# Keeping the narrow TensorE tiles of a fast-weight and attention kernel 128 wide

## The chip, the cores and the metric

The kernel runs on one core of a Trainium2 chip. The metric is the device time of one execution in microseconds (us). Three executions of the kernel before took 1216.61, 1216.76 and 1218.85 us, so its median is 1216.76 us. The profile is one further execution.

## The reference

The input x is 16 sequences of 256 tokens of width 128, in float32. Two blocks are applied one after the other.

The first block is a recurrent "fast weight" layer. It walks over the 16 sequences in order and carries four small parameters, W1 (32x128), b1 (32), W2 (128x32) and b2 (128). For each sequence it takes one gradient step on them and then applies the new ones:

```
xn = layernorm(x[n]);  z = xn @ t_k.T;  y = xn @ t_v.T
recon(p, z) = z + gelu(z @ W1.T + b1) @ W2.T + b2          # hidden width 32
p  = p - 0.001 * grad( mean((recon(p, z) - y)**2) )
x[n] = x[n] + recon(p, xn @ t_q.T)
```

The second block is one transformer layer on the result: layernorm, rmsnorm, a product with the weights of queries, keys and values (128x1536) plus a bias, rotary embedding, attention of 16 heads of width 64 with a window and a sink term, a projection plus a bias, rmsnorm, a gate of 32 experts plus a bias, the best 4 of them, and their feed-forward products, weighted and added.

## The kernel before, in words

Each engine runs its own program, and semaphores order them. There are three parts: `prepare` (first loads and constants), `layers` (everything up to the choice of experts) and `experts` (the expert products and the final sum). The change touches the first two.

`layers` is one software pipeline of 20 iterations n = 0 to 19. In iteration n five stages work on five different sequences: the fast-weight step on sequence F = n, its output and the first norm on O = n - 1, queries, keys and values on N = n - 2, attention on A = n - 3, and projection, second norm, gate and choice of experts on B = n - 4. All of them are alive from n = 4 to n = 15. An iteration has 12 slots u = 0 to 11, one for each attention unit. The order in every slot is written out by hand, once for each engine, and every engine works strictly in that order.

In a slot TensorE does: the scores of unit u + 2 (a mask product, L360 or L364, then the products of queries and keys, L361 or L366), in even slots one chunk of queries, keys and values (`qkv`, L527 to L542), the side stages that the table at L614 names, the products of unit u - 1 with the values (L393), in odd slots the transposes of the rotated chunk (L552), and the transposes of the probabilities of unit u (L377). The side stages with short names in the change are `a_products` (slot 2, L429 and L431), `z_rows` (slot 3, L440 and L443), `residual_cols` (slot 5, L453 and L455), `residual_rows` (slot 6, L464, L465, L467), `hidden_grad` (slot 7, L478), `output` (slot 8, L491, L492), `gradients` (slot 10, L503 to L509), and `project` and `gate`, which add a bias.

A bias is added by a TensorE product of its own, `bias` (L345): a tile of ones with 3 rows times the bias, which is held as three bfloat16 parts in the 3 rows of `bias3`. It stands ahead of the product that it belongs to and opens the sum in PSUM. It is used six times an iteration for the chunks (512 columns), twice for the projection (128 columns) and twice for the gate (32 columns).

VectorE does in slot u: the quotients of unit u (L662 to L668), the maxima of unit u + 2 (L679), in even slots the rotary products (L814 to L818) and then the small steps L686 and L689, and its side stages. The transposes L377 of a slot wait for the quotients of the same slot. ScalarE takes exponentials (L985) and copies PSUM out. GpSimd adds the two rotary products (L1120) and sends rows to the experts.

The fast-weight layer has one PSUM bank, `side_f`. Its inner tensors have the width that they need: `fast` is 128 x 64 (W1 and W2 side by side), `fast2` is 33 x 128 (W2 transposed and b2), `b1` 32 x 1, `aT` and `hT2` have 32 and 33 partitions, `h` has 33 columns per token tile and `da` has 32.

Of the kernel before, what the change touches and what calls it, by code (L numbers as in the profile page):

```python
# [100 lines left out]
def program(nc, a, out):  # L101
    with ExitStack() as ctx:
# [17 lines left out]
        m["bias3"] = sb("bias3_bf", [3, NB], BF16)  # L120
# [23 lines left out]
        for n in ("first_loaded", "x_loaded", "small_loaded", "attn_loaded", "moe_loaded", "tail_zeroed"):  # L144
            m[n] = ctx.enter_context(nc.semaphore(n))
# [9 lines left out]
FIRST_LOADS, X_LOADS, SMALL_LOADS, ATTN_LOADS, MOE_LOADS = 10, 2, 9, 5, 2  # L155
# [4 lines left out]
def loads(m):  # L160
# [29 lines left out]
    assert [len(v) for v in signals.values()] == [FIRST_LOADS, X_LOADS, SMALL_LOADS, ATTN_LOADS, MOE_LOADS]  # L190
# [29 lines left out]
def layers(m):  # L220
# [12 lines left out]
    with ExitStack() as ctx:  # L233
# [3 lines left out]
        def ps(name):  # L237
# [7 lines left out]
        aT, hT2 = sb("aT", [HID, 2, TOK]), sb("hT2", [HID + 1, 2, TOK])  # L245
        h, r, rT = sb("h", [P, TPS, HID + 1]), sb("r", [P, TPS, D]), sb("rT", [P, TOK])
        a_tok, expo, tanh, num, den, inv, cdf, apdf, da = (
            sb(n, [P, TPS, HID]) for n in "a_tok expo tanh num den inv cdf apdf da".split())
# [30 lines left out]
            "filled part constants bias_in ready stat0 rs0 xn xT_ps xT z_ps zT a_ps aT az_ps a_tok z expo gelu tanh slope apdf sloped "  # L279
# [61 lines left out]
        def _(pe):  # L341
            mm, tr = nc.tensor.matmul, nc.tensor.transpose

            def bias(dst, c0, c1):
                mm(dst, m["ones_bf"][0:3, :], m["bias3"][:, c0:c1], start=True, stop=False)  # L345
# [76 lines left out]
            def a_products(n, par):  # L422
# [5 lines left out]
                if live(F):  # L428
                    ins = mm(side_f[0:HID, 0:TOK], fast[:, 0:HID], zT[:, 0, :], start=True, stop=True)  # L429
                if live(O):  # L430
                    ins = mm(side_f[0:HID, TOK:], fast[:, 0:HID], zT[:, 1, :], start=True, stop=True)  # L431
                ins.then_inc(s["a_ps"], 1)

            def z_rows(n, par):
# [4 lines left out]
                for t in range(TPS):  # L439
                    mm(side_f[:, P + t * P:P + (t + 1) * P], xnT[:, par, t * P:(t + 1) * P], m["tkT"][:],  # L440
                       start=True, stop=True)
                for t in range(TPS):
                    ins = tr(side_f[:, t * HID:(t + 1) * HID], aT[:, 0, t * P:(t + 1) * P], ident[0:HID, 0:HID])  # L443
# [13 lines left out]
            def residual_rows(n, par):  # L457
# [4 lines left out]
                for t in range(TPS):  # L462
                    dst, tok = side_f[:, P + t * P:P + (t + 1) * P], slice(t * P, (t + 1) * P)
                    mm(dst, xnT[:, par, tok], dkvT[:], start=True, stop=False)  # L464
                    mm(dst, hT2[:, 0, tok], fast2[:], start=False, stop=True)  # L465
                for t in range(TPS):
                    ins = tr(side_f[:, t * (HID + 1):(t + 1) * (HID + 1)], hT2[:, 0, t * P:(t + 1) * P],  # L467
                             ident[0:HID + 1, 0:HID + 1])
                ins.then_inc(s["hr_ps"], 1)

            def hidden_grad(n, par):
# [5 lines left out]
                for t in range(TPS):  # L477
                    ins = mm(side_f[:, t * HID:(t + 1) * HID], rT[:, t * P:(t + 1) * P], fast[:, HID:],  # L478
                             start=True, stop=True)
# [15 lines left out]
            def gradients(n, par):  # L495
# [8 lines left out]
                for t in range(TPS):  # L504
                    mm(side_f[0:HID + 1, P:2 * P], h[:, t, :], r[:, t, :], start=(t == 0), stop=(t == TPS - 1))
                for t in range(TPS):
                    mm(side_f[:, 0:HID], z[:, t, :], da[:, t, :], start=(t == 0), stop=(t == TPS - 1))
                for t in range(TPS):
                    ins = mm(side_f[0:HID, 2 * P:2 * P + 1], da[:, t, :], h[:, t, HID:HID + 1],  # L509
# [137 lines left out]
            pe.wait_ge(m["first_loaded"], FIRST_LOADS * 16)  # L647
            pe.wait_ge(s["ready"], 4)
# [3 lines left out]
        def _(v):  # L652
# [51 lines left out]
            def a_bias(n, par):  # L704
# [6 lines left out]
                V.tensor_scalar(aT[:].rearrange("p a t -> p (a t)")[:, lo:hi], side_f[0:HID, lo:hi], b1[:], TINY,  # L711
                                ALU.add, ALU.add).then_inc(s["aT"], 1)

            def a_rows(n, par):
# [4 lines left out]
                V.tensor_copy(a_tok[:], tiles(side_f[:, 0:TPS * HID])).then_inc(s["a_tok"], 1)  # L719
                V.tensor_copy(z[:], tiles(side_f[:, P:P + TOK])).then_inc(s["z"], 1)  # L720
# [22 lines left out]
            def slope_cdf(n, par):  # L743
# [4 lines left out]
                V.tensor_copy(h[:], tiles(side_f[:, 0:TPS * (HID + 1)])).then_inc(s["h"], 1)  # L748
                V.tensor_copy(r[:], tiles(side_f[:, P:P + TOK])).then_inc(s["r"], 1)
# [6 lines left out]
            def hidden_grad(n, par):  # L756
# [5 lines left out]
                V.tensor_tensor(da[:], tiles(side_f[:, 0:TPS * HID]), cdf[:], ALU.mult).then_inc(s["da"], 1)  # L762
# [24 lines left out]
            def update(n, par):  # L787
# [808 lines left out]
```

## Time and profile before

| | us |
|---|---|
| median of 3 executions | 1216.76 |
| profiled execution | 1214.99 |
| its span, first to last instruction | 1213.2 |
| TensorE matmuls busy | 1050.1 (87%) |
| VectorE busy | 846.9 (70%) |
| ScalarE busy | 628.6 (52%) |
| GpSimd busy | 484.8 (40%) |
| attention starts (n = 3) | 95.3 |
| n = 4 to n = 15, twelve iterations with all stages | 141.3 to 792.4 |

Busy times of TensorE's matmuls are modelled and overlap one another, so for this engine the starts of the instructions say more than their durations. A row of the timeline gives the start, the duration of the merged run, the engine, the line, the operation, what is written from what, rows*columns of the array that the instruction uses, and the moving operand. A float32 product shows as two passes, so `x2` is one product. The idle time before a row, and what ended it, stand in brackets.

### The profile page before, as it was taken

How to read it: one execution, taken by the hardware profiler on the slowest of the kernel's cores; microseconds unless marked ns; L12 is line 12 of the kernel's file. 1: busy time of each engine (PE TensorE's matmuls, PEld its weight loads, DVE VectorE, ACT ScalarE, POOL GpSimd, SP SyncE). 2: the span in 40 equal slices, each digit the busy share in tenths (PEclk: the TensorE clock that was granted, in tenths of full speed). 3: DMA queues.
4: the chain of work that ended last, by engine and by line, in shares of the span. 5: the costliest groups of instructions: out<-in, count | busy, mean ns of one | idle time of the engine just before them, and what ended most of it. 6: DMA issues, size and time to landing. Idle time of an engine off the chain costs nothing. (4 is left out here: it accounts for less than half of the span.)

```text
span 1213.2 us, 21566 instructions
## 1 busy us (share of the span) xinstructions
PE 1050.1 (87%) x6356; PEld 708.2 (58%) x6356; DVE 846.9 (70%) x3025; ACT 628.6 (52%) x2211; POOL 484.8 (40%) x644
## 2 busy tenths in 40 slices
PE   4889999999999999999999999999997398788710
PEld 1545666666666666666666666655565287677610
DVE  3448888879797888879797888979884344333308
ACT  1027565656656565656656565666663155444400
POOL 2221214243433334243433334243332357777760
PEclk8699999999999999999999999999998599989955
DMA  5900000000000000000000000000055144444119
GB/s 138 263 22 1 2 1 15 6 20 1 20 1 21 11 11 17 4 20 2 20 4 18 11 10 21 1 21 3 18 209 203 55 119 131 133 110 110 53 53 341
DMA packets 65542, 67.29 MB, mean 55 GB/s; under 512 B 14962, under 2 KB 50707, under 8 KB 65427
## 3 DMA queue, kind: packets, MB, share of 16 engines
q1 hardware_dynamic: 51858, 44.13, 12.3%
q0 software_dynamic: 9216, 19.68, 4.7%
q10 hardware_dynamic: 4352, 2.10, 0.6%
q8 instruction: 53, 0.87, 0.3%
q14 instruction: 63, 0.51, 0.1%
HBM read 30.34 MB, written 35.52 MB: 54 GB/s over the span
## 5 line engine op out<-in xcount | busy, mean ns | idle before, releaser
L1120 POOL TENSOR_TENSOR l_t_cos<-l_t_cos,l_t_sin 128x512 f32<-128x512 f32 (+1 forms) x96 | 104.1, 1085 | 421.8 <-DVE l_t_sin L818 421.7
L985 ACT ACTIVATE l_prob<-l_score,l_nm 128x256 f32<-128x256 f32 (+1 forms) x512 | 213.2, 439 | 1.6 <-DVE l_nm L686 1.5
L996 ACT COPY l_probT<-l_turned 128x512 f32<-128x512 f32 x192 | 112.8, 588 | 144.3 <-PE l_turned L377 142.4
L1314 POOL DMA_INDIRECT expert_out<-e_yo,e_dest x160 | 153.2, 958 | 69.1 <-issue 36.6
L679 DVE TENSOR_REDUCE l_mx<-l_score 128x2 f32<-128x512 f32 (+1 forms) x192 | 131.7, 686 | 66.9 <-PE l_score L361 55.3
L96 POOL DMA_INDIRECT expert_rows<-h,slot x128 | 126.8, 991 | 47.5 <-issue 34.6
L668 DVE TENSOR_SCALAR l_prob<-l_prob,l_rec 128x256 f32<-128x256 f32 (+1 forms) x512 | 136.7, 319 | 6.8
L377 PE MATMUL l_turned<-ident_sb,l_prob 128*128 128x128 f32 x768 | 122.3, 282 | 21.2 <-DVE l_prob L668 19.8
L361 PE MATMUL l_score<-l_kpad,l_qT 128*128 128x512 f32 x256 | 130.7, 592 | 0.0
L393 PE MATMUL l_turned<-l_probT,l_vv 128*64 128x128 f32 x1536 | 126.8, 286 | 2.0 <-ACT l_probT L996 2.0
L393 PEld LDWEIGHTS l_turned<-l_probT,l_vv 128*64 128x64 f32 x1536 | 80.2, 136 | 65.8 <-ACT l_probT L996 35.1
L985 ACT ACTIVATION_READ_ACCUMULATOR l_prob<-l_score,l_nm 128x1 f32 x512 | 114.2, 223 | 0.0
L377 PEld LDWEIGHTS l_turned<-ident_sb,l_prob 128*128 128x128 f32 x768 | 83.3, 141 | 47.1 <-issue 47.1
L541 PE MATMUL l_side_q<-wqkv_sb,l_hT 128*128 128x512 f32 x186 | 105.6, 650 | 0.0
L689 DVE TENSOR_TENSOR l_es<-l_nm,negsink 128x2 f32<-128x2 f32 (+1 forms) x192 | 100.3, 522 | 6.6
L1455 ACT ACTIVATE e_yo<-e_p_y,e_mine 128x128 f32<-128x128 f32 x160 | 45.6, 368 | 85.1 <-DMA expert_out<-e_yo,e_dest 75.7
L1396 DVE COPY e_hidT<-e_p_h 128x512 f32<-128x512 f32 x40 | 27.7, 692 | 86.5 <-PE e_p_h L1522 84.8
L1512 PE MATMUL e_p_up<-wup_sb,e_xT 128*128 x320 | 83.0, 406 | 0.0
L814 DVE TENSOR_TENSOR l_t_cos<-l_side_q,rope_sb 128x512 f32<-128x512 f32 (+1 forms) x93 | 55.6, 598 | 32.2 <-PE l_side_q L541 32.2
L570 PE MATMUL l_side_g<-wproj_sb,l_yT 128*128 128x128 f32 x512 | 73.8, 288 | 0.0
L1531 PE MATMUL e_p_y<-wdown_sb,e_hidT 128*128 x320 | 47.0, 293 | 26.6 <-ACT e_yo L1455 23.8
L570 PEld LDWEIGHTS l_side_g<-wproj_sb,l_yT 128*128 128x128 f32 x512 | 65.3, 195 | 4.6 <-issue 1.0
(237 smaller groups left out, 2006.8 us busy)
## 6 DMA issues: line engine op xcount, KB each, us to landing
expert_rows<-zeros SPq DMA_DIRECT2D x32, 350.0 KB
e_xt<-expert_rows SPq DMA_DIRECT2D x160, 70.0 KB
e_rows<-expert_out SPq DMA_DIRECT2D x16, 512.0 KB, 5.8
wup_sb<-in_wup SPq DMA_DIRECT2D x1, 4096.0 KB, 14.7
expert_out<-e_yo,e_dest POOLq DMA_INDIRECT x160
expert_rows<-zeros SPq DMA_DIRECT2D x32, 70.0 KB, 2.4
expert_rows<-h,slot POOLq DMA_INDIRECT x128, 2.3
out_x<-e_res ACTq DMA_DIRECT2D x16, 128.0 KB, 5.7
```

Of the source, the lines that this page charges most:

```text
L96: m["nc"].gpsimd.indirect_dma_start(m["xs"], bass.IndirectOffsetOnAxis(ap=m["slot"][:, par, c:c + 1], axis=0), m["h2"][:, par, c // TOPK, ...
L361: mm(dst[:], qT[:, ap, pairs[0], P:TOK], kpad[:, ap, g2, :, :], start=False, stop=True) \
L377: ins = tr(turned[u % 2][:, k * P:(k + 1) * P], prob[:, u % 2, k * P:(k + 1) * P], ident[:])
L393: ins = mm(dst, vv[:, ap, k if second else 0, g * DH:(g + 1) * DH], probT[:, u % 2, blk * P:(blk + 1) * P], start=(k == 0 or not second), ...
L541: mm(dst[:], hT[:, t * P:(t + 1) * P], m["wqkv"][:, part * 512:(part + 1) * 512], start=False, stop=True).then_inc(s["qkv_ps"], 1)
L570: ins = mm(side_g[:, cols], yT[:, par, p, cols], m["wproj"][:, p, :], start=False, stop=(p == PAIRS - 1))
L668: ins = V.tensor_scalar(prob[:, b, j * k:(j + 1) * k], prob[:, b, j * k:(j + 1) * k], rec[:, b, j:j + 1], None, ALU.mult)
L679: V.tensor_reduce(mx[:, b, 0:w], score[u % 3][:].rearrange("p (h k) -> p h k", h=w), AX.X, ALU.max).then_inc(s["mx"], 1)
L985: ins = A_.activation(prob[:, b, cols], score[u % 3][:, cols], ACT.Exp, bias=nm[:, b, j:j + 1], scale=0.125, accum_out=sums[:, b, j:j + 1])
L996: A_.copy(probT[:, u % 2, :], turned[u % 2][:]).then_inc(s["probT"], 1)
L1120: g.tensor_tensor(t_cos[:, c % 2, 0:w], t_cos[:, c % 2, 0:w], t_sin[:, c % 2, 0:w], ALU.add).then_inc(s["added"], 1)
L1314: g_.indirect_dma_start(m["ys"], bass.IndirectOffsetOnAxis(ap=dest[:, g % FOUND, j:j + 1], axis=0), yo[:, g % YO, j, :], None).then_inc(se ...
```

## The change

`bias3` gets 128 partitions, with zeros in 125 of them, and is multiplied by the full 128-row tile of ones. `fast`, `fast2`, `b1`, `aT`, `hT2`, `h` and `da` are kept 128 wide, with zeros in the rest, and TensorE reads and writes them at full width. Where z is put in `side_f` moves from column 128 to column 256. VectorE clears the widened tiles: four memsets in `prepare`, three at the start of `layers`. The five loads into `fast`, `fast2` and `b1` get a semaphore of their own and are issued after the first three memsets. TensorE and VectorE wait for that semaphore too before they start.

```
-        m["bias3"] = sb("bias3_bf", [3, NB], BF16)
+        m["bias3"] = sb("bias3_bf", [P, NB], BF16)
-        m["fast"] = sb("fast", [P, 2 * HID])
-        m["fast2"] = sb("fast2", [HID + 1, P])
-        m["b1"] = sb("b1_sb", [HID, 1])
+        m["fast"] = sb("fast", [P, 2, P])
+        m["fast2"] = sb("fast2", [P, P])
+        m["b1"] = sb("b1_sb", [P, 1])
...
             start_loads(m, sp, ["first_loaded"])
+            sp.wait_ge(m["cleared"], 3)
+            start_loads(m, sp, ["fast_loaded"])
+        @block.vector
+        def _(v):
+            for n in ("fast", "fast2", "b1"):
+                nc.vector.memset(m[n][:], 0.0).then_inc(m["cleared"], 1)
+            nc.vector.memset(m["bias3"][:], 0.0)
...
-        aT, hT2 = sb("aT", [HID, 2, TOK]), sb("hT2", [HID + 1, 2, TOK])
-        h, r, rT = sb("h", [P, TPS, HID + 1]), sb("r", [P, TPS, D]), sb("rT", [P, TOK])
+        aT, hT2 = sb("aT", [P, 2, TOK]), sb("hT2", [P, 2, TOK])
+        h, r, rT = sb("h", [P, TPS, P]), sb("r", [P, TPS, D]), sb("rT", [P, TOK])
+        da = sb("da", [P, TPS, P])
...
-                mm(dst, m["ones_bf"][0:3, :], m["bias3"][:, c0:c1], start=True, stop=False)
+                mm(dst, m["ones_bf"][:], m["bias3"][:, c0:c1], start=True, stop=False)
...
-                    ins = mm(side_f[0:HID, 0:TOK], fast[:, 0:HID], zT[:, 0, :], start=True, stop=True)
+                    ins = mm(side_f[:, 0:TOK], fast[:, 0, :], zT[:, 0, :], start=True, stop=True)
...
-                    ins = tr(side_f[:, t * HID:(t + 1) * HID], aT[:, 0, t * P:(t + 1) * P], ident[0:HID, 0:HID])
+                    ins = tr(side_f[:, t * P:(t + 1) * P], aT[:, 0, t * P:(t + 1) * P], ident[:])
...
-                    ins = tr(side_f[:, t * (HID + 1):(t + 1) * (HID + 1)], hT2[:, 0, t * P:(t + 1) * P],
-                             ident[0:HID + 1, 0:HID + 1])
+                    ins = tr(side_f[:, t * P:(t + 1) * P], hT2[:, 0, t * P:(t + 1) * P], ident[:])
...
-                    mm(side_f[0:HID + 1, P:2 * P], h[:, t, :], r[:, t, :], start=(t == 0), stop=(t == TPS - 1))
+                    mm(side_f[:, P:2 * P], h[:, t, :], r[:, t, :], start=(t == 0), stop=(t == TPS - 1))
...
-                    ins = mm(side_f[0:HID, 2 * P:2 * P + 1], da[:, t, :], h[:, t, HID:HID + 1],
+                    ins = mm(side_f[:, 2 * P:2 * P + 1], da[:, t, :], h[:, t, HID:HID + 1],
...
-                V.tensor_scalar(aT[:].rearrange("p a t -> p (a t)")[:, lo:hi], side_f[0:HID, lo:hi], b1[:], TINY,
+                V.tensor_scalar(aT[:].rearrange("p a t -> p (a t)")[:, lo:hi], side_f[:, lo:hi], b1[:], TINY,
...
+            V.memset(h[:], 0.0)
+            V.memset(da[:], 0.0)
+            V.memset(hT2[:], 0.0).then_inc(s["cleared"], 1)
+            v.wait_ge(s["cleared"], 1)
             V.memset(hT2[HID:HID + 1, :, :], 1.0).then_inc(s["ready"], 1)
             v.wait_ge(m["first_loaded"], FIRST_LOADS * 16)
+            v.wait_ge(m["fast_loaded"], FAST_LOADS * 16)
```

## Rows read from the trace of the kernel before

**Rows 1.** Stretches: busy time and count of each engine, TensorE's granted clock, DMA share, GB/s.
```profile
52.60:66.20 13.60, 12.48 (x36) 6.38 (x37) 3.48 (x15) 0.85 (x2) 3.17 (x10) 0.50 0.57 145
95.30:141.30 46.00, 45.99 (x278) 28.83 (x279) 40.20 (x133) 30.84 (x115) 9.26 (x15) 1.00 0.00 1
141.30:792.40 651.10, 636.75 (x3998) 414.25 (x3997) 548.78 (x1977) 402.01 (x1478) 231.28 (x340) 1.00 0.03 11
489.00:521.10 32.10, 30.90 (x203) 20.11 (x201) 30.32 (x110) 20.72 (x74) 10.57 (x19) 1.00 0.01 2
```

**Rows 2.** Waits of VectorE, 141.3 to 792.4 us: total us, times, longest.
```profile
DVE l_mx L679 <- PE l_score L361: 45.0, 36, 1.6
DVE l_t_cos L814 <- PE l_side_q L541: 21.1, 37, 0.7
DVE l_mx L679 <- PE l_score L366: 9.0, 12, 0.8
```

**Rows 3.** Waits of TensorE, same stretch.
```profile
PE l_turned L377 <- DVE l_prob L668: 13.0, 24, 0.6
```

**Rows 4.** Timeline of TensorE, iteration n = 10, slots 1 and 2.
```profile
472.18 1.02 PE L361 MATMUL l_score<-l_kpad,l_qT 128*128 128x512 f32 x2
473.03 0.59 PE L415 MATMUL l_side_f<-l_xnT,tkT_sb 128*128 128x256 f32 x2
...
473.90 1.05 PE L570 MATMUL l_side_g<-wproj_sb,l_yT 128*128 128x128 f32 x8
474.88 0.66 PE L393 MATMUL l_turned<-l_probT,l_vv 128*64 128x128 f32 x8
...
476.18 0.38 PE L360 MATMUL l_score<-mask,ident_bf 128*128 128x512 bf16 x1
476.39 1.02 PE L361 MATMUL l_score<-l_kpad,l_qT 128*128 128x512 f32 x2
477.35 0.39 PE L345 MATMUL l_side_q<-bias_bf,ones_bf 3*128 3x512 bf16 x1
477.67 1.12 PE L541 MATMUL l_side_q<-wqkv_sb,l_hT 128*128 128x512 f32 x2
478.72 0.62 PE L429 MATMUL l_side_f<-l_zT,fast 128*32 128x256 f32 x2
...
479.70 0.22 PE L345 MATMUL l_side_g<-bias_bf,ones_bf 3*128 3x128 bf16 x1
479.86 1.16 PE L570 MATMUL l_side_g<-wproj_sb,l_yT 128*128 128x128 f32 x8
480.95 0.66 PE L393 MATMUL l_turned<-l_probT,l_vv 128*64 128x128 f32 x8
```

**Rows 5.** The same, slot 3.
```profile
483.11 0.61 PE L440 MATMUL l_side_f<-tkT_sb,l_xnT 128*128 128x128 f32 x4
483.64 0.31 PE L443 MATMUL l_side_f<-ident_sb,l_aT 32*128 32x32 f32 x2
483.88 1.16 PE L570 MATMUL l_side_g<-wproj_sb,l_yT 128*128 128x128 f32 x8
```

**Rows 6.** Bias products by their tile: durations in ns, first and last start.
```profile
L345 PE MATMUL l_side_q<-bias_bf,ones_bf x93: 384/385/604, 62.1 to 883.1; 3*128 3x512 bf16 x93
L345 PE MATMUL l_side_g<-bias_bf,ones_bf x64: 184/214/282, 144.1 to 940.0; 3*128 3x128 bf16 x32, 3*128 3x32 bf16 x32
```

**Rows 7.** Timeline of VectorE, n = 10, slot 8.
```profile
506.60 0.69 DVE L814 TENSOR_TENSOR l_t_cos<-l_side_q,rope_sb 128x512 f32<-128x512 f32 x1 [0.36 <-PE l_side_q L541]
```

**Rows 8.** Timeline of TensorE, n = 10, slot 6.
```profile
497.12 0.49 PE L465 MATMUL l_side_f<-fast,l_hT 33*128 33x128 f32 x2
497.54 0.49 PE L464 MATMUL l_side_f<-l_dkvT,l_xnT 128*128 128x128 f32 x2
```

**Rows 9.** Timeline of VectorE, start of the kernel.
```profile
5.90 0.48 DVE L962 MEMSET l_hT<- 1x512 f32 x1 [5.90 <-PEq L203]
...
24.13 0.87 DVE L938 BATCH_NORM_STATS2 l_stats<-x_all 128x6 f32<-128x128 f32 x4 [8.88 <-DMA x_all<-in_x]
```

More of the change, by code:

```diff
@@ L143, in program @@
         m["bias_f"] = sb("bias_f", [NB_ROWS, NB // NB_ROWS])
-        for n in ("first_loaded", "x_loaded", "small_loaded", "attn_loaded", "moe_loaded", "tail_zeroed"):
+        for n in ("cleared", "first_loaded", "fast_loaded", "x_loaded", "small_loaded", "attn_loaded", "moe_loaded", "tail_zeroed"):
             m[n] = ctx.enter_context(nc.semaphore(n))
@@ L189, in loads @@
     }
-    assert [len(v) for v in signals.values()] == [FIRST_LOADS, X_LOADS, SMALL_LOADS, ATTN_LOADS, MOE_LOADS]
+    assert [len(v) for v in signals.values()] == [FIRST_LOADS, FAST_LOADS, X_LOADS, SMALL_LOADS, ATTN_LOADS, MOE_LOADS]
     return signals
@@ L277, in layers @@
         names = (
-            "filled part constants bias_in ready stat0 rs0 xn xT_ps xT z_ps zT a_ps aT az_ps a_tok z expo gelu tanh slope apdf sloped "
+            "filled cleared part constants bias_in ready stat0 rs0 xn xT_ps xT z_ps zT a_ps aT az_ps a_tok z expo gelu tanh slope apdf sloped "
             "rT_ps rT hr_ps h r dh_ps da g_ps w out_ps x1 "
@@ L428, in a_products @@
                 if live(F):
-                    ins = mm(side_f[0:HID, 0:TOK], fast[:, 0:HID], zT[:, 0, :], start=True, stop=True)
+                    ins = mm(side_f[:, 0:TOK], fast[:, 0, :], zT[:, 0, :], start=True, stop=True)
                 if live(O):
-                    ins = mm(side_f[0:HID, TOK:], fast[:, 0:HID], zT[:, 1, :], start=True, stop=True)
+                    ins = mm(side_f[:, TOK:], fast[:, 0, :], zT[:, 1, :], start=True, stop=True)
                 ins.then_inc(s["a_ps"], 1)
@@ L462, in residual_rows @@
                 for t in range(TPS):
-                    dst, tok = side_f[:, P + t * P:P + (t + 1) * P], slice(t * P, (t + 1) * P)
+                    dst, tok = side_f[:, TOK + t * P:TOK + (t + 1) * P], slice(t * P, (t + 1) * P)
                     mm(dst, xnT[:, par, tok], dkvT[:], start=True, stop=False)
@@ L477, in hidden_grad @@
                 for t in range(TPS):
-                    ins = mm(side_f[:, t * HID:(t + 1) * HID], rT[:, t * P:(t + 1) * P], fast[:, HID:],
+                    ins = mm(side_f[:, t * HID:(t + 1) * HID], rT[:, t * P:(t + 1) * P], fast[:, 1, 0:HID],
                              start=True, stop=True)
@@ L504, in gradients @@
                 for t in range(TPS):
[L505 removed]
+                    mm(side_f[:, P:2 * P], h[:, t, :], r[:, t, :], start=(t == 0), stop=(t == TPS - 1))
                 for t in range(TPS):
[L507 removed]
+                    mm(side_f[:, 0:HID], z[:, t, :], da[:, t, 0:HID], start=(t == 0), stop=(t == TPS - 1))
                 for t in range(TPS):
[L509 removed]
+                    ins = mm(side_f[:, 2 * P:2 * P + 1], da[:, t, :], h[:, t, HID:HID + 1],
                              start=(t == 0), stop=(t == TPS - 1))
@@ L718, in a_rows @@
                 v.wait_ge(s["az_ps"], F + 1)
-                V.tensor_copy(a_tok[:], tiles(side_f[:, 0:TPS * HID])).then_inc(s["a_tok"], 1)
-                V.tensor_copy(z[:], tiles(side_f[:, P:P + TOK])).then_inc(s["z"], 1)
+                V.tensor_copy(a_tok[:], tiles(side_f[:, 0:TOK])[:, :, 0:HID]).then_inc(s["a_tok"], 1)
+                V.tensor_copy(z[:], tiles(side_f[:, TOK:2 * TOK])).then_inc(s["z"], 1)
                 v.wait_ge(s["a_tok"], F + 1)
@@ L747, in slope_cdf @@
                 v.wait_ge(s["hr_ps"], F + 1)
-                V.tensor_copy(h[:], tiles(side_f[:, 0:TPS * (HID + 1)])).then_inc(s["h"], 1)
-                V.tensor_copy(r[:], tiles(side_f[:, P:P + TOK])).then_inc(s["r"], 1)
+                V.tensor_copy(h[:, :, 0:HID + 1], tiles(side_f[:, 0:TOK])[:, :, 0:HID + 1]).then_inc(s["h"], 1)
+                V.tensor_copy(r[:], tiles(side_f[:, TOK:2 * TOK])).then_inc(s["r"], 1)
                 v.wait_ge(s["h"], F + 1)
@@ L761, in hidden_grad @@
                 v.wait_ge(s["dh_ps"], F + 1)
-                V.tensor_tensor(da[:], tiles(side_f[:, 0:TPS * HID]), cdf[:], ALU.mult).then_inc(s["da"], 1)
+                V.tensor_tensor(da[:, :, 0:HID], tiles(side_f[:, 0:TPS * HID]), cdf[:], ALU.mult).then_inc(s["da"], 1)
             def output(n, par):
```

26 lines of the change are left out of this document (15 added, 11 removed).

## The prediction

> **What bounds the kernel now.** I read the stretches first, then the waits of the two busiest engines, then TensorE's order of work in one iteration. Twelve of the 20 iterations carry all stages and take 651.1 of 1213.2 us, 54.26 us each. TensorE is busy in 636.75 of these us at a granted clock of 1.00, VectorE in 548.78 [rows 1]. TensorE hardly waits: 13.0 us in 24 waits, two an iteration, both on VectorE's quotients [rows 3]. VectorE waits for TensorE far more, 75.1 us or 6.3 us an iteration [rows 2]. So TensorE comes first, but the waits are not spread evenly. In iteration n = 10 VectorE waits in slots 1 to 4, and from 489.0 us (slot 4) to 521.1 us (end of slot 11) it is busy 30.32 of 32.10 us [rows 1]. The only wait for TensorE inside that stretch is 0.36 us at 506.60 [rows 7]; the other 1.4 us are in no row of these waits. TensorE's waits stand there too, at the ends of slots 5 and 11. Hence an iteration has two halves: slots 0 to 4, about 22 us, go by TensorE, and slots 5 to 11 go by VectorE. A us that TensorE saves in the first half shortens the iteration; in the second half it becomes a longer wait of TensorE, after the first 0.36 us.
>
> **What a narrow tile costs now.** The starts in one undisturbed run of instructions show it [rows 4].
> - From the pair L361 to a full-size product takes 0.85 us (472.18 to 473.03), to the 3-row bias 0.96 (476.39 to 477.35): 0.10 more on entering a 3-row product.
> - The bias has 512 bfloat16 columns, like the mask product. Mask to L361 takes 0.21, bias to L541 0.32: 0.10 more on leaving.
> - The pair L541, as large as L361, takes 1.05 to the next start, 0.20 more. Of this 0.10 is the second pass, which starts late after a switch, and 0.10 the entry into the 32-column L429.
>
> So a switch of the array's shape costs about 0.10 us, and the second pass behind it another 0.10. One chunk with its bias loses 0.30, and there are 93 + 3 of them by the rows and the six per sequence of the code [rows 6].
>
> **The change part by part, one full iteration.** After the change all these tiles are 128*128, as their neighbours are, so I price each sequence by its full-size twin.
> - Slot 0: chunk 0.30; entry into the 128-column bias of the projection 0.10; that bias and its eight passes L570 take 1.25 (479.70 to 480.95), against 0.98 for eight passes with no switch ahead (473.90 to 474.88) plus the bias, whose time would be 0.05 by its columns and 0.11 by the pace of L570: saving 0.16 to 0.22. I take 0.15, the pace and a little less for the rounding. Sum 0.55, taken as 0.54.
> - Slot 2: chunk and entry into L429 0.39. L429 to the next bias takes 0.98 (478.72 to 479.70), its twin of four passes with 256 columns 0.87 (473.03 to 473.90): 0.12. Bias and L570 0.15. Sum 0.66. The weights of L429 grow from 32 to 128 columns, but the twin has 128 too.
> - Slot 3: L440, L443 and L570 up to its end take 0.77 + 1.09. The two transposes L443 grow from 32 to 128 columns, so six passes at 0.11 stand ahead of 0.98 [rows 5]: saving 0.21.
> - Slot 4: chunk 0.30. Slot 1: nothing.
> - Sum of the half that TensorE sets: 1.71 us. VectorE's waits there are each longer than what is taken from them (0.5 to 1.3 us against 0.2 to 0.6), so it doesn't become the bound.
> - Slots 5 to 8: two more chunks (0.60) and the 33-row products. L465 to L464 takes 0.42 for two passes of 128 columns [rows 8], where the pace of L570 is 0.22. The sum up to the rotary product of slot 8 is over 1 us, so the wait of 0.36 goes whole. Behind it VectorE is late next, and the rest is TensorE waiting.
> - Slot 10: L509, four passes of one column, gets weights of 128 columns: up to 0.11 each, 0.44 in all, against a chunk's 0.30. It lies in VectorE's half and ahead of TensorE's wait at slot 11: nothing.
> - VectorE, ScalarE: the same number of elements per partition in L711, L748, L792, L794 and the rest, only more partitions or a stride. I take zero; L711 on 32 partitions shows no advantage over full-size copies of its length. If each of these nine instructions lost 0.05, it would cost 0.3 in the second half.
>
> That is 1.71 + 0.36 = 2.07 us an iteration, 24.9 us in twelve.
>
> **The rest.** n = 3 has no projection, and TensorE is busy 45.99 of 46.00 us [rows 1]: by the same prices 1.2 up to slot 4, then VectorE's waits in slots 8 and 10, 1.1 more: 2.3 (between 1.2 and 3.5). n = 16 and 17 have the chunks and projections, 1.8 and 1.9; n = 18 and 19 only projection and gate, 1.3: together 5.0 (3 to 6). In n = 1 and 2 there is no attention to fill the gaps, and one sequence's products follow each other through TensorE, VectorE and ScalarE. There the 33-row products and six chunks lie on the path, partly at a clock of 0.50 [rows 1]; L467 and L509 grow. I estimate 2.5 gained (0.5 to 5). n = 0 gives nothing: VectorE's input statistics pace it. The `experts` part is not touched.
>
> **Front costs.** The memsets in `prepare` lie beside SP's loads. The three of `layers` are the size of the one shown, 0.48 us [rows 9], so about 1.2 us in all; VectorE later waits 8.88 us for x, until 24.13 [rows 9], and covers them. SP's new wait is for memsets that are done by the time its first five loads are issued; behind it are the loads of x, so if it were late by 1 us, it would cost 1 us.
>
> Sum: 24.9 + 2.3 + 5.0 + 2.5 = 34.7 us. The profiled execution has 1214.99 us, 1.8 around its span, which stay; it would become 1180.3. The median before is 1.8 above it, so I predict 1182 us.
>
> **A rule against the change.** In rows 4 the pair L361 follows at full speed, so the weights of its second pass were loaded while the first ran, in the same rows of the array. The Trainium skill ("TensorE: Matmul & The Clock Gate", section on packing small matmuls) says that a weight load overlaps a running matmul only when the row group differs. By that rule a full-height tile is the worst neighbour, and the late second pass would stay late; the rows disagree, and the sum goes by them.
>
> **The rivals.**
> - Only entry and exit vanish, the late second pass stays (this is what that rule would do). Six late passes lie in slots 0 to 4 (0.64 us), so 1.07 + 0.36 = 1.43 an iteration, 17.2 in twelve, the rest in proportion 6.5: 1193 us. Against it: every late pass in rows 4 comes right after a switch, and none elsewhere. 10%.
> - TensorE's savings pass whole, because VectorE's order turns out to shorten too. Slots 5 to 10 would then give their 2.6 us (three chunks 0.9, the rest the 33-row products and the gate's biases): 4.3 x 12 = 52 and 11 around, 1154 us. Against it: 30.32 busy of 32.10 [rows 1]. 6%.
> - VectorE or ScalarE takes over in the first half as well, by chains that now end just behind TensorE (ScalarE's copy ahead of L415 is such a one): half the gain, 1199 us. Against it: VectorE's waits of 6.3 us an iteration [rows 2]. 7%.
> - The gaps are not the shape's but belong to opening a sum or to `side_f`; then only costs are added, 1217 us. Against it: the mask product opens a sum as well and has no gap. 3%.
> - Slower: TensorE's clock. It is at 0.50 from 52.6 to 66.2 us with 12.48 of 13.60 us busy [rows 1], and 1.00 from 66.2 on. If less work in flight kept it at 0.50 longer, each us of a stretch that goes by TensorE, such as n = 3, would cost another; this decides from 35 us of such work, and through the whole of n = 3 it would give about 1225 us. Against it: the change takes some 1 us of work from that stretch, and n = 3 is busy without a gap. 3%.
>
> **How the numbers follow.** The forecast has 71%, and alone would range over 1174 to 1190. The range takes in the first rival, and most of the third: 1168 to 1199 us. Faster by over 0.2% (about 2.4 us, what a measurement can tell here): 0.93; within: 0.04; slower: 0.03.
>
> **What would show it.** Right: L361 to L345 at 0.86, L345 to L541 at 0.21, L541 to the next at 0.86; iterations of 52.2 us; VectorE's wait at L814 in slot 8 gone, its waits in slots 1 to 4 down by 1.7; TensorE's waits for L668 grown from 1.1 to over 3 us an iteration. Wrong: intervals of 0.96 at the bias (the shape is not the cause), or right intervals with iterations of 53 us or more (another engine took over), or of 50 (VectorE's half went by TensorE after all).

## The result, and the profile after

The changed kernel takes 1179.59 us (median of 8 runs, 1176.96 to 1180.82) against 1216.68 us for the kernel before (8 runs, 1214.56 to 1218.85). The ratio is 0.9691 with a 95% interval of 0.9679 to 0.9704, a gain of 37.1 us. The forecast was 1182, a gain of 34.7. The profiled execution of the changed kernel has 1179.55 us, with a span of 1177.8.

Line numbers have moved: L345 is now L356, L361 is L372, L366 is L377, L377 is L388, L393 is L404, L541 is L551, L570 is L580, L668 is L679, L679 is L690, L689 is L700, L814 is L826, L860 is L872.

The busy times in the page of the changed kernel (us, share of the span, instructions):

```profile
PE 986.5 (84%) x6356; PEld 717.2 (61%) x6356; DVE 845.4 (72%) x3032; ACT 628.9 (53%) x2211; POOL 484.7 (41%) x644
```

TensorE had 1050.1 us (87%) and VectorE 846.9 (70%) before. The stretches of the changed kernel: n = 3, the twelve full iterations, the part of iteration n = 10 from slot 4 to the end of slot 11, and n = 17. They answer to [rows 1].

```profile
92.30:136.00 43.70, 43.38 (x279) 29.53 (x280) 39.73 (x132) 31.13 (x116) 9.22 (x15) 1.00 0.00 1
136.00:759.50 623.50, 587.87 (x3998) 419.42 (x3996) 546.04 (x1977) 401.79 (x1478) 231.33 (x340) 1.00 0.03 11
467.90:499.70 31.80, 28.83 (x205) 20.19 (x205) 30.25 (x111) 21.24 (x77) 10.55 (x19) 1.00 0.01 2
807.20:854.60 47.40, 42.67 (x278) 27.47 (x276) 39.97 (x139) 29.28 (x115) 17.22 (x20) 0.96 0.04 13
```

The same 3998 products of the twelve iterations keep TensorE busy 587.87 us in place of 636.75, so 48.9 us went from it. The stretch became only 27.6 us shorter. VectorE's busy time is unchanged within 0.5% (548.78 to 546.04). In the part that goes by VectorE, TensorE's busy time fell by 2.1 us (30.90 to 28.83) and VectorE's stayed (30.32 to 30.25).

The waits of both engines in the twelve iterations (us in total, times, longest) answer to [rows 2] and [rows 3]. VectorE:

```profile
DVE l_mx L690 <- PE l_score L372: 36.2, 36, 1.6
DVE l_t_cos L826 <- PE l_side_q L551: 9.2, 24, 0.4
DVE l_mx L690 <- PE l_score L377: 4.6, 12, 0.4
```

TensorE:

```profile
PE l_turned L388 <- DVE l_prob L679: 18.7, 36, 0.8
PE l_side_g L613 <- DVE l_picked L896: 14.5, 12, 1.2
PE l_side_f L488 <- DVE l_r L760: 1.9, 12, 0.2
```

VectorE's waits for TensorE fell from 75.1 to 50.0 us, 2.1 an iteration. TensorE's waits for VectorE grew from 13.0 to 35.1 us, 1.8 an iteration. Of what TensorE no longer does, one part became time saved, and the other became its own waiting.

TensorE's order of work in slot 2 of n = 10, in the changed kernel, answers to [rows 4]:

```profile
456.47 0.38 PE L371 MATMUL l_score<-mask,ident_bf 128*128 128x512 bf16 x1
456.68 1.02 PE L372 MATMUL l_score<-l_kpad,l_qT 128*128 128x512 f32 x2
457.54 0.38 PE L356 MATMUL l_side_q<-bias_bf,ones_bf 128*128 128x512 bf16 x1
457.76 1.02 PE L551 MATMUL l_side_q<-wqkv_sb,l_hT 128*128 128x512 f32 x2
458.62 0.59 PE L440 MATMUL l_side_f<-l_zT,fast 128*128 128x256 f32 x2
459.05 0.59 PE L442 MATMUL l_side_f<-l_zT,fast 128*128 128x256 f32 x2
459.48 0.22 PE L356 MATMUL l_side_g<-bias_bf,ones_bf 128*128 128x128 bf16 x1
459.54 1.11 PE L580 MATMUL l_side_g<-wproj_sb,l_yT 128*128 128x128 f32 x8
460.58 0.66 PE L404 MATMUL l_turned<-l_probT,l_vv 128*64 128x128 f32 x8
```

Read the starts. L372 to the bias is now 0.86 (0.96 before), the bias to L551 0.22 (0.32), and L551 to the next product 0.86 (1.05). L440 to the next bias, once 0.98, is the 0.86 of 458.62 to 459.48, and the bias with its eight passes takes 1.10 in place of 1.25. The bias itself has 0.38 in the column of durations, and had 0.39 before. The pair behind it went from 1.12 to 1.02, which is its late second pass; the rest of the loss shows only between starts.

Here is the whole difference by parts, from the starts of the iterations in the profiled executions. The last column is a second profile of the same changed kernel.

| part | before | after | gained | forecast | gained, second profile |
|---|---|---|---|---|---|
| up to the start of n = 3 | 95.3 | 92.3 | 3.0 | 2.5 | 5.0 |
| n = 3 | 46.04 | 43.69 | 2.3 | 2.3 | 2.4 |
| n = 4 to 15 | 651.1 | 623.5 | 27.6 | 24.9 | 27.8 |
| n = 16 | 49.51 | 47.68 | 1.8 | 1.8 | 1.8 |
| n = 17 | 47.75 | 47.45 | 0.3 | 1.9 | 2.0 |
| from n = 18 on | 323.5 | 323.2 | 0.3 | 1.3 | 0.3 |
| span | 1213.2 | 1177.8 | 35.4 | 34.7 | 39.3 |

### The profile page after: what moved, and what is told of

Its sections match the earlier page's. It is cut to its first block and busy times, and to the rows that moved or that the text cites. A ratio compares the mean times of both kernels' runs of the same rounds, so it can differ in the third digit from the quotient of the medians.

```text
span 1177.8 us, 21575 instructions
## 1 busy us (share of the span) xinstructions
PE 986.5 (84%) x6356; PEld 717.2 (61%) x6356; DVE 845.4 (72%) x3032; ACT 628.9 (53%) x2211; POOL 484.7 (41%) x644
## 5 line engine op out<-in xcount | busy, mean ns | idle before, releaser
L690 DVE TENSOR_REDUCE l_mx<-l_score 128x2 f32<-128x512 f32 (+1 forms) x192 | 131.7, 686 | 52.2 <-PE l_score L372 46.3
L388 PE MATMUL l_turned<-ident_sb,l_prob 128*128 128x128 f32 x768 | 122.4, 282 | 25.1 <-DVE l_prob L679 25.1
L679 DVE TENSOR_SCALAR l_prob<-l_prob,l_rec 128x256 f32<-128x256 f32 (+1 forms) x512 | 136.8, 321 | 6.8
L372 PE MATMUL l_score<-l_kpad,l_qT 128*128 128x512 f32 x256 | 131.5, 595 | 0.0
L404 PE MATMUL l_turned<-l_probT,l_vv 128*64 128x128 f32 x1536 | 126.6, 286 | 2.3 <-ACT l_probT L1013 2.3
L404 PEld LDWEIGHTS l_turned<-l_probT,l_vv 128*64 128x64 f32 x1536 | 80.1, 136 | 66.7 <-ACT l_probT L1013 39.7
L388 PEld LDWEIGHTS l_turned<-ident_sb,l_prob 128*128 128x128 f32 x768 | 82.6, 141 | 51.7 <-issue 51.4
L700 DVE TENSOR_TENSOR l_es<-l_nm,negsink 128x2 f32<-128x2 f32 (+1 forms) x192 | 98.6, 513 | 6.6
L551 PE MATMUL l_side_q<-wqkv_sb,l_hT 128*128 128x512 f32 x186 | 96.5, 601 | 0.0
L580 PE MATMUL l_side_g<-wproj_sb,l_yT 128*128 128x128 f32 x512 | 70.1, 280 | 0.0
L1529 PEld LDWEIGHTS e_p_up<-wup_sb,e_xT 128*128 128x128 f32 x320 | 63.3, 209 | 8.0
L1092 ACT COPY l_qT<-l_side_q 128x512 f32<-128x512 f32 x62 | 36.2, 584 | 59.1 <-PE l_side_q L562 59.1
```

The costliest lines, as they stand in the source:

```text
L372: mm(dst[:], qT[:, ap, pairs[0], P:TOK], kpad[:, ap, g2, :, :], start=False, stop=True) \
L388: ins = tr(turned[u % 2][:, k * P:(k + 1) * P], prob[:, u % 2, k * P:(k + 1) * P], ident[:])
L404: ins = mm(dst, vv[:, ap, k if second else 0, g * DH:(g + 1) * DH], probT[:, u % 2, blk * P:(blk + 1) * P], start=(k == 0 or not second), ...
L679: ins = V.tensor_scalar(prob[:, b, j * k:(j + 1) * k], prob[:, b, j * k:(j + 1) * k], rec[:, b, j:j + 1], None, ALU.mult)
L690: V.tensor_reduce(mx[:, b, 0:w], score[u % 3][:].rearrange("p (h k) -> p h k", h=w), AX.X, ALU.max).then_inc(s["mx"], 1)
L700: V.tensor_tensor(es[:, b, 0:w], nm[:, b, 0:w], sink, ALU.subtract).then_inc(s["es_in"], 1)
```

## The experiments

The change has two parts, the biases and the inner maps with their layer. Each was first run alone, then the cause (the shape of the array) was put to the test by the number of rows, then the claim of the two halves by work added to each, and last what bounds the second half.

**The biases alone.** The kernel before, with this edit:

```diff
-        m["bias3"] = sb("bias3_bf", [3, NB], BF16)
+        m["bias3"] = sb("bias3_bf", [P, NB], BF16)
...
+        @block.vector
+        def _(v):
+            nc.vector.memset(m["bias3"][:], 0.0)
...
-                mm(dst, m["ones_bf"][0:3, :], m["bias3"][:, c0:c1], start=True, stop=False)
+                mm(dst, m["ones_bf"][:], m["bias3"][:, c0:c1], start=True, stop=False)
```

> The kernel before, with bias3 alone kept 128 rows high and read at full height; the inner tensors stay narrow. If the cost is the switch of the array's shape: the bias products' neighbours come at 0.86, 0.21 and 0.86 us as in the kernel after, slot 0 saves 0.54, slot 2 0.45, slot 4 0.30, and VectorE's half the same 0.56 that the full change gives it, 1.85 us an iteration, 22.2 in twelve, 5.5 around: 1189 us. If the gaps belong to opening a sum: 1217 us. If the gains of the two halves of the change simply add up to the 37 us of both: about 1189 here too, and then 1207 for the other half.

Measured: 1188.13 us, ratio 0.978 (0.9754 to 0.9806) to 1214.61 for the kernel before on the same chip. The full iteration takes 52.41 us.

**The inner maps alone.** The changed kernel, with the biases as they were:

```diff
-        m["bias3"] = sb("bias3_bf", [P, NB], BF16)
+        m["bias3"] = sb("bias3_bf", [3, NB], BF16)
...
-                mm(dst, m["ones_bf"][:], m["bias3"][:, c0:c1], start=True, stop=False)
+                mm(dst, m["ones_bf"][0:3, :], m["bias3"][:, c0:c1], start=True, stop=False)
```

> The kernel after, with bias3 back to 3 rows. Shape theory with two paces: only 0.12 (slot 2) and 0.21 (slot 3) lie in TensorE's half, and the widened products of slots 6 to 8 alone are enough to take the 0.56 us of VectorE's half: 0.89 us an iteration, 10.7 in twelve, 3.5 around: 1202.5 us, so the two parts alone sum to about 42 us, more than the 37 of both together, since either of them gives the 0.56. If TensorE set the pace everywhere: slots 5 to 8 and 10 count whole, 1.5 us an iteration and 1195 us. If gains simply add: 1207 us.

Measured: 1201.10 us, ratio 0.9875 (0.9853 to 0.9897); the full iteration takes 53.33 us. In iterations, the parts gain 1.85 and 0.92 us, together 2.77, and the whole change 2.29. From start to start, slots 5 to 11 become 0.57 us shorter with the biases alone, 0.59 with the inner maps alone and 0.58 with both: either of them ends TensorE's lateness there, and it can be ended only once. Slots 0 to 4 become 1.28 and 0.33 us shorter, and 1.72 with both, so 0.1 us there comes only with both. In the whole program the parts gain 26.5 and 13.5 us, 40 for 37, where 42 had been expected.

**How many rows make a narrow product.** The changed kernel, with the bias product on R = 64 rows in one run and on R = 65 in the other:

```diff
-                mm(dst, m["ones_bf"][:], m["bias3"][:, c0:c1], start=True, stop=False)
+                mm(dst, m["ones_bf"][0:R, :], m["bias3"][0:R, c0:c1], start=True, stop=False)
```

> The kernel after, with the bias product reading 64 rows of ones and of bias3 instead of 128; the tiles stay as they are. 
Measured: 64 rows 1200.58 us, ratio 0.9868 (0.9844 to 0.9893), iteration 53.34; 65 rows 1178.39 us, ratio 0.970 (0.9675 to 0.9725), iteration 51.96. The order of TensorE's work with 64 rows:

```profile
459.97 1.03 PE L377 MATMUL l_score<-l_kpad,l_qT 128*128 128x256 f32 x4
460.93 0.39 PE L356 MATMUL l_side_q<-bias_bf,ones_bf 64*128 64x512 bf16 x1
461.25 1.12 PE L551 MATMUL l_side_q<-wqkv_sb,l_hT 128*128 128x512 f32 x2
462.21 0.38 PE L417 MATMUL l_side_f<-ident_sb,l_xn 128*128 128x128 f32 x2
```

With 65 rows:

```profile
454.27 1.02 PE L372 MATMUL l_score<-l_kpad,l_qT 128*128 128x512 f32 x2
455.13 0.38 PE L356 MATMUL l_side_q<-bias_bf,ones_bf 65*128 65x512 bf16 x1
455.35 1.02 PE L551 MATMUL l_side_q<-wqkv_sb,l_hT 128*128 128x512 f32 x2
456.21 0.59 PE L440 MATMUL l_side_f<-l_zT,fast 128*128 128x256 f32 x2
```

64 rows give 0.96, 0.32 and 0.96, the numbers of the kernel before; its third, 1.05, had one more switch behind it. 65 rows give 0.86, 0.22 and 0.86, those of the changed kernel. The bias opens the same sum, in the same place, with the same 512 columns, in both. So neither the work in the product nor its place costs the time, but the other shape of the array: 22 us of the program between 64 and 65 rows. The Trainium skill ("TensorEngine Tiling (Array Packing)", sections Available Configurations and Key Properties) lists modes with 64 and with 32 rows beside the untiled one with 128, and says that a change of mode drains TensorE. The rows agree that entering and leaving the 64-row shape takes time; that it is a drain is the Trainium skill's account. The price is 0.10 us into the narrow shape, 0.10 out of it, and 0.10 on the second pass behind.

**Narrow in columns.** L429 used 32 columns of the array, and came 1.05 us after L541. In the run with the inner maps alone the bias ahead is as narrow as before, and L440 has 128 columns; it comes 0.96 us after L551. So entering 32 columns cost 0.09. The change leaves one kind of product at 64 columns, the products with the values (L404), twelve times an iteration. In slot 2 of the changed kernel the last pass L580 and the first two L404 are

```profile
460.37 0.28 PE L580 MATMUL l_side_g<-wproj_sb,l_yT 128*128 128x128 f32 x1
460.58 0.33 PE L404 MATMUL l_turned<-l_probT,l_vv 128*64 128x128 f32 x2
```

They start 0.21 apart, where the passes L580 start 0.11 apart: the cost of entering is there too. The 0.98 that the prediction takes for eight passes with no switch ahead holds it as well, in both kernels, so it falls out of the difference. But the eight passes L404 start in pairs, 0.007 us apart, and take 0.58 us in all (460.58 to the next product at 461.16), where eight passes at the pace of L580 would take 0.89. No run here widens them.

**Work added to either half.** The changed kernel, with three products of 256 bfloat16 columns, about 0.32 us together, whose result nobody reads. In one run they stand at the end of slot 1, in the half that TensorE paces:

```diff
+            def extra(n, par):
+                if live(n - 4):
+                    for _ in range(3):
+                        mm(side_g[:, 256:512], m["ones_bf"][:], filler[:, 0:256], start=True, stop=True)
+            side[1] = side[1] + [extra]
```

> The kernel after with three more bfloat16 products of 256 columns (0.11 us each, their result is not used) in slot 1 of every iteration with stage B, n = 4 to 19. Two-pace theory: slot 1 goes by TensorE, so an iteration grows by all of 0.32 us, 51.96 to 52.28, and the kernel by 4.5 to 5 us: 1184.3 us. If VectorE had become the bound everywhere (the third rival): no change, 1179.6.

In the other they stand behind TensorE's longest wait, in VectorE's half:

```diff
+            def extra(n, par):
+                if live(n - 4):
+                    pe.wait_ge(s["picked"], (n - 4) * TPS + TPS)
+                    for _ in range(3):
+                        mm(side_g[:, 256:512], m["ones_bf"][:], filler[:, 0:256], start=True, stop=True)
+            side[9] = [extra] + side[9]
```

> The same three products in slot 9, behind the wait for the picks. Two-pace theory: TensorE waits for VectorE at the end of slots 9 (0.40 us) and 11 (0.93 us) anyway, so the iteration stays at 51.96 and the kernel at 1179.6 us. If TensorE's time counted everywhere (the second rival): 1184.3 us.

Measured: slot 1 gives 1187.06 us, ratio 0.9759 (0.9737 to 0.9781), iteration 52.28, longer by the whole 0.32. Slot 9 gives 1180.95 us, ratio 0.9697 (0.9668 to 0.9727), iteration 51.96, longer by nothing. The total for slot 1 is 2.8 us over the 1184.3 expected. The profile is of its execution of 1183.15 us, and fits; the other three executions took 1186.85 to 1187.46, and what they spent 4 us on is in no profile. TensorE's waits show where the added work went. With it in slot 1:

```profile
PE l_turned L388 <- DVE l_prob L686: 18.6, 36, 0.8
PE l_side_g L613 <- DVE l_picked L903: 14.4, 12, 1.2
```

With it in slot 9:

```profile
PE l_turned L388 <- DVE l_prob L687: 15.8, 24, 0.8
PE l_side_g L637 <- DVE l_picked L904: 14.4, 12, 1.2
```

In slot 1 no wait shrinks (18.6 and 14.4 us, as without the additions). In slot 9 the wait that follows takes them in: 18.7 became 15.8 us, with 24 waits in place of 36. The same work costs its full length in slot 1 and nothing in slot 9.

**VectorE's half made shorter.** TensorE now waits 2.9 us an iteration for VectorE. What VectorE could shed is seen in its timeline behind the rotary products of slot 4 in the changed kernel, where a step on 128x2 elements that takes 0.16 elsewhere takes 1.27:

```profile
469.49 1.27 DVE L700 TENSOR_TENSOR l_es<-l_nm,negsink 128x2 f32<-128x2 f32 x1
...
482.18 0.16 DVE L700 TENSOR_TENSOR l_es<-l_nm,negsink 128x2 f32<-128x2 f32 x1
```

Beside it, in GpSimd's timeline, stands the sum of the rotary halves, from 469.47 to 470.73:

```profile
469.47 1.26 POOL L1137 TENSOR_TENSOR l_t_cos<-l_t_cos,l_t_sin 128x512 f32<-128x512 f32 x1 [4.02 <-DVE l_t_sin L830]
```

The two end together. The Trainium skill ("SBUF — State Buffer", section on the two separate sides) says that VectorE and GpSimd share a pair of ports, and that a VectorE instruction with two inputs in SBUF waits for a GpSimd instruction that reads there and started first. L700 has two such inputs and starts 0.02 us after the sum. If so, GpSimd's sum costs VectorE more than doing it itself would. To try it, VectorE does the sum, directly behind the two products, and GpSimd's step goes:

```diff
+                w = heads * DH
+                v.wait_ge(s["sin"], 2 * (N * CHUNKS + c) + 2)
+                V.tensor_tensor(t_cos[:, c % 2, 0:w], t_cos[:, c % 2, 0:w], t_sin[:, c % 2, 0:w], ALU.add) \
+                    .then_inc(s["added"], 1)
...
-                g.tensor_tensor(t_cos[:, c % 2, 0:w], t_cos[:, c % 2, 0:w], t_sin[:, c % 2, 0:w], ALU.add).then_inc(s["added"], 1)
```

> The kernel after with the sum of the two rotary products (GpSimd L1137, 128x512 or 128x256) moved to VectorE, behind its own wait, and GpSimd's removed. Theory: VectorE's half holds three steps L700 of 1.27 us and one L795 of 1.27 that take 0.16 and 0.34 where GpSimd is idle; they wait for GpSimd's sum to end. Without it 4.2 us leave VectorE's half, and four sums of about 0.7 us enter: 1.4 us less an iteration, some 20 us in all, 1159 us. Rival: these steps are long for another reason; then VectorE only gets 3.4 us more work an iteration, its half grows by 2.8 and the kernel is near 1220 us.

Measured: 1154.91 us, ratio 0.9495 (0.9474 to 0.9516), the fastest kernel of the study and 25 us below the changed one. The iteration takes 50.45 us in place of 51.96. VectorE's timeline:

```profile
457.37 0.69 DVE L833 TENSOR_TENSOR l_t_cos<-l_t_cos,l_t_sin 128x512 f32<-128x512 f32 x1
457.98 0.15 DVE L697 SCALAR_TENSOR_TENSOR l_nm<-l_mx,negsink 128x2 f32<-128x2 f32 x1
458.17 0.16 DVE L700 TENSOR_TENSOR l_es<-l_nm,negsink 128x2 f32<-128x2 f32 x1
```

The twelve iterations as one stretch:

```profile
133.00:738.20 605.20, 586.78 (x3997) 418.61 (x3996) 525.06 (x2047) 402.90 (x1478) 157.52 (x268) 1.00 0.04 12
```

VectorE does 70 instructions more (2047 for 1977) and is busy 21.0 us less (546.04 to 525.06). The sum costs it 0.69 us, and L700 is back at 0.16. That it was the sum on GpSimd that held L700 is shown by this; that it was the ports is the Trainium skill's account, which nothing here contradicts.

**The same edit on the kernel before.** If VectorE's half has nothing to do with TensorE's, the edit must bring as much without the change.

> The kernel before, narrow tiles and all, with the rotary sum moved from GpSimd to VectorE as in the last study. Two-pace theory: VectorE gets as much out of its half as there (1.5 us an iteration), but with narrow tiles TensorE is late in slots 6 to 8 already (VectorE waits 0.36 us for it in slot 8), so of the 0.7 us up to there only the 0.35 ahead of TensorE's wait in slot 5 pass: about 1.1 us an iteration, 17 us in all, 1199.5 us. If the two changes are independent: 25 us as on the kernel after, 1191.5.

Measured: 1199.34 us, ratio 0.987 (0.9854 to 0.9887) to 1215.85; the iteration goes from 54.25 to 53.09. It gains 1.16 us on the kernel before and 1.52 on the changed one. Before the change, TensorE takes over as VectorE gets faster: slots 6, 7, 8 and 10 stay at 5.55, 4.04, 5.09 and 5.32 us from start to start, and the gain is in slots 5, 9 and 11. TensorE's waits for L668 fall from 13.0 to 2.3 us, and VectorE gets a new wait, for the gate's product:

```profile
DVE l_glog L864 <- PE l_side_g L592: 4.4, 11, 0.4
```

Each of the two edits moves the limit that the other one meets.

**The half-clock stretch in n = 17.** In the profile of the changed kernel, n = 17 gained only 0.3 us, and part of it ran with TensorE at half its clock. TensorE's timeline there:

```profile
844.09 0.19 PE L613 MATMUL l_side_g<-masksum,ones_bf 128*128 128x32 bf16 x1 [1.85 <-DVE l_picked L896]
...
845.78 1.82 PE L372 MATMUL l_score<-l_kpad,l_qT 128*128 128x512 f32 x2
```

The same place as a stretch:

```profile
846.20:849.20 3.00, 3.00 (x5) 0.83 (x3) 1.33 (x4) 1.92 (x11) 0.00 (x0) 0.50 0.00 0
```

The pair L372 has 1.82 us in place of 1.02, at a granted clock of 0.50, the lower level of 1.2 GHz. Ahead of it TensorE had waited 1.85 us. One theory was that the longer waits of n = 17 bring it about. So three products that keep TensorE busy were put ahead of its waits in the second half of that iteration alone:

```diff
+                    if n == SEQS + 1 and u >= 5:
+                        keep_clock(3, side_f)
```

> The kernel after with three filler products of 512 columns (0.22 us each) ahead of the transposes in slots 5 to 11 of n = 17 only, where TensorE waits up to 2.0 us for VectorE. In the profile of the kernel after the clock was at half for 3.4 us there, and n = 17 took 47.45 us, against 45.77 in the run with 65 rows, which had no such stretch. If TensorE's idle time brought the slow stretch: none in n = 17, which takes 45.8 to 46.5 us, and the kernel 0 to 1.5 us less than 1179.6. If the stretch comes by chance of its own: n = 17 as long as before in one profile or the other, and 4.5 us of fillers partly added: 1180 to 1182 us.

Measured: 1179.62 us, ratio 0.9699 (0.9677 to 0.9721). The half-clock stretch was gone from its place in the profile, but one of the same length stood at 804.8 us, at the end of n = 16, where nothing had been edited. n = 17 at 47.83 us was no shorter, but it now holds the added products. That decides nothing. So the unedited changed kernel was run once more.

> The changed kernel once more, for a second profile of it. If the stretch of 3.4 us at half clock in n = 17 comes by chance: none there this time, n = 17 takes 45.8 us and not 47.45, and everything from 136 us to the end of n = 15 is as in the first profile (51.96 us an iteration). If the longer waits of TensorE force it: the stretch is there again.

Measured: 1175.63 us in one execution. The same wait, and no stretch behind it:

```profile
841.82 0.19 PE L613 MATMUL l_side_g<-masksum,ones_bf 128*128 128x32 bf16 x1 [1.85 <-DVE l_picked L896]
...
843.51 1.02 PE L372 MATMUL l_score<-l_kpad,l_qT 128*128 128x512 f32 x2
```

The clock is 1.00 through the whole of n = 17:

```profile
804.90:850.70 45.80, 41.07 (x279) 27.14 (x278) 40.00 (x140) 29.28 (x115) 17.23 (x20) 1.00 0.04 14
```

n = 17 takes 45.75 us, a gain of 2.0. The identical program, with the identical wait of 1.85 us, shows the stretch in one execution and not in the other. It costs 1.7 us where it falls, and the program's text alone doesn't decide whether it does. The profile with work added in slot 9 has the stretch in n = 17 again (845.1 to 848.5 us, n = 17 in 47.41), and the one with 65 rows has none there. What decides it stays open.

## Why the prediction was right, and where it was not

The total came within 2.4 us of the median, inside the likeliest case's own range. In the first profile it is within 0.7 us of the span's gain (34.7 for 35.4), and that is partly luck: 2.7 us too little in the twelve iterations stand against 2.6 too much from n = 17 on. Without the half-clock stretch in n = 17, and with shorter ones ahead of n = 3, the second profile gained 39.3. By its steps:

- **The price of a narrow tile** was right to 0.01 us. Each of the three intervals named ahead was found (0.86, 0.22 for 0.21, 0.86), and the runs with 64 and 65 rows show that the shape is the cause.
- **TensorE's half** was right. The slots of n = 10, start to start, in the kernel before and in the changed one: slot 0 from 5.09 to 4.55 (0.54, forecast 0.54), slot 1 the same, slot 2 from 5.85 to 5.19 (0.66, forecast 0.66), slot 3 from 4.24 to 4.03 (0.21, forecast 0.21), slot 4 from 3.62 to 3.32 (0.30, forecast 0.30). Together 1.72 us, for 1.71 forecast.
- **VectorE's half** was the term that was mis-sized: 0.36 forecast, 0.58 measured. From the rotary product of slot 4 to the first mask product of the next iteration it takes 31.63 us (468.03 to 499.66), and took 32.21 (488.92 to 521.13). The forecast took the idle time that the row of slot 8 shows, 0.36 us [rows 7]. But VectorE's instructions overlap when none waits. This is the same place in the changed kernel:

```profile
484.56 0.69 DVE L690 TENSOR_REDUCE l_mx<-l_score 128x2 f32<-128x512 f32 x1
485.16 0.68 DVE L826 TENSOR_TENSOR l_t_cos<-l_side_q,rope_sb 128x512 f32<-128x512 f32 x1
```

L826 starts 0.60 after L690, whose 0.69 has not ended: 0.09 overlap. A wait that goes is worth its idle time and this overlap, 0.45 in all. The rest stands in slot 7, where nothing had been named as a wait. Before the change:

```profile
503.05 0.16 DVE L689 TENSOR_TENSOR l_es<-l_nm,negsink 128x2 f32<-128x2 f32 x1
503.25 0.22 DVE L860 COPY l_glog<-l_side_g 128x64 f32<-128x64 f32 x1
```

After it:

```profile
482.18 0.16 DVE L700 TENSOR_TENSOR l_es<-l_nm,negsink 128x2 f32<-128x2 f32 x1
482.26 0.22 DVE L872 COPY l_glog<-l_side_g 128x64 f32<-128x64 f32 x1
```

The copy of the gate's sums came 0.20 after its predecessor, and now comes after 0.08. TensorE's last gate product L592 ran from 502.80 to 503.21 before, just ahead of the copy, and its twin L602 from 480.83 to 481.22 now, a full us ahead of it. So some 0.12 us were a wait for TensorE that showed as 0.04 of idle time. Both together are the 0.58, and 0.22 us too little in each of twelve iterations is 2.6 of the 2.7 us between the 24.9 forecast and the 27.6 measured.
- **TensorE's growing wait** was nearly right in size and wrong in place. For L679 (once L668) it grew from 1.1 to 1.6 us an iteration, not to over 3; with the waits for L896 and L760 it is 2.9. The step from "TensorE waits more" to one line was not founded: whichever of VectorE's results is asked for next takes a share. VectorE's waits fell by 2.1 us an iteration, where 1.7 was named for slots 1 to 4 and 0.4 for slot 8.
- **The grown weights of slot 10**, L509 before and L519 now, were right: its four passes of one column take 0.51 us (494.10 to 494.61) for 0.22 (516.17 to 516.39 before), a loss of 0.29 where up to 0.44 was feared. It lies in VectorE's half and cost nothing, as forecast.
- **n = 3 and n = 16** were right to 0.1 us.
- **n = 17** was right (1.9 for 2.0) in the execution without a half-clock stretch, and cut to 0.3 in the one with it.
- **n = 18 and later** missed: 1.3 forecast, 0.3 measured in both profiles. The forecast summed TensorE's savings there without reading who paces that part. It does hold at the projection: L372 to the bias is 0.86 (861.26 to 862.12), for 0.95 before, so the intervals did shrink. But n = 19 ends by another path. Its second norm (h, L852 before, L864 now) waits for GpSimd, which works in order and is held ahead of it by a wait for the DMA of zeros into the rows of the experts. Before, and in the second profile of the changed kernel:

```profile
930.96 1.06 POOL L96 DMA_INDIRECT expert_rows<-h,slot  x1 [8.81 <-DMA expert_rows<-zeros]
937.16 0.88 DVE L852 TENSOR_SCALAR h<-l_x,l_ss 128x128 f32<-128x128 f32 x2 [3.49 <-POOL l_ss L1152]
```

```profile
891.46 1.06 POOL L96 DMA_INDIRECT expert_rows<-h,slot  x1 [9.08 <-DMA expert_rows<-zeros]
897.67 0.88 DVE L864 TENSOR_SCALAR h<-l_x,l_ss 128x128 f32<-128x128 f32 x2 [7.13 <-POOL l_ss L1169]
```

VectorE's wait grew from 3.49 to 7.13 us and took up what TensorE was earlier. Up to a step of GpSimd shortly ahead of its wait (`l_prod`, at 920.90 before, 885.09 and 881.13 in the two profiles of the changed kernel), n = 18 and 19 had gained 0.8 us in both. From there the DMA let GpSimd go on 0.8 and 0.3 us later than before.
- **The front** gained 3.0 and 5.0 us in the two profiles, for 2.5 forecast (0.5 to 5). TensorE's clock is part of it. Ahead of n = 3 it was at 0.50 for 23.9 us from 18.5 and 13.7 from 52.6 in the profile of before, 37.6 us in all. In the first profile of the changed kernel it was so for 17.1, 17.1 and 3.4 us, again 37.6, and in the second for 6.8, 13.7 and 3.4, together 23.9. The run with the biases alone has the same stretches as before and gained 1.3 us in the front. No run parts the clock from the shorter products of the whole change, and with this much difference between two profiles one term of 2.5 us cannot be called confirmed.

**The rivals.** That the late second pass stays is refuted by the interval of 0.86 behind the bias, and here the measurement decides against the sentence of the Trainium skill ("TensorE: Matmul & The Clock Gate", section on packing small matmuls) from which it was taken. The pair L372 uses all rows twice in a row; its first pass starts at 456.68 and runs 0.59 us, and the weights of its second are loaded inside that time, in the same rows:

```profile
456.69 0.19 PEld L372 LDWEIGHTS l_score<-l_kpad,l_qT 128*128 128x128 f32 x1
```

That all of TensorE's savings pass is refuted by slot 9: added work is free there. That VectorE takes over in the first half is refuted by slot 1, where added work costs its full length. That opening a sum costs the gaps is refuted by 64 against 65 rows. The slower clock did not come in the size that was feared: n = 3 ran at 1.00 in both profiles of the changed kernel. A small form of it did show in three other runs, and whether the change has a part in it stays open. With work in slot 9, for one, the clock was at 0.50 for 3.4 us from 90.7 on, and n = 3 took 45.38 us for 43.7.

## What to carry to other kernels

A lone product of 64 rows or fewer between full-size ones is worth filling up with zeros: on this kernel (3, 33 and 64 rows) its switch cost 0.1 us in, 0.1 out and 0.1 on the second pass behind, while the zeros cost nothing wherever the moving columns set the pace (four passes of a single column did grow by 0.3 us in all). Narrow columns were padded here from 32 or 33 only. Those of 64 were left as they were; they cost 0.1 us to enter too, but their passes start in pairs, which full-size passes don't. Look for the cost between the starts: the durations show only the late second pass. What a saving is worth depends on the stretch in which it lies: find for each stretch which engine goes without gaps, count savings there in full and elsewhere only up to the next wait, and add to each removed wait the overlap that its two neighbours have when they don't wait.

## What the runs showed of the hardware that was not expected

- 65 rows cost no more than 128 next to full-size products, and 64 rows cost 0.10 us to enter and 0.10 to leave, as 3 rows do.
- Entering 32 or 64 columns cost about 0.1 us too, and passes on 64 columns started in pairs, 0.007 us apart.
- A VectorE instruction on 128x2 elements took 1.27 us in place of 0.16 beside a GpSimd sum over 128x512. Giving the sum to VectorE cost 0.69 us and took 1.52 us off each iteration of 51.96.
- TensorE's clock fell to its lower level for 3.4 us in one execution and not in the next of the same program, with the same wait of 1.85 us ahead of it; it cost 1.7 us.
